# Compact keys for three attentions: projected for 512 tokens at once, split by TensorE and ScalarE, stored to DRAM and placed by DMA

## The chip, the cores and the metric

The kernel runs on one core of one Trainium2 chip. The metric is device time in microseconds (us) of one execution, the median of several; less is better.

## What is computed

Four layers, each a cross attention over a context of 8 x 128 tokens and then a feed-forward block, on x of 8 x 128 x 128 in float32. The change touches the keys of the attentions of layers 1, 2 and 3; layer 0 has the context itself as keys.

```python
x = x + _L0_xattn_ref(_layernorm(x), ctx, ctx)                 # heads of ctx itself
x = x + _L0_ffn_ref(_layernorm(x), w_gate, w_up, w_down)       # BitNet-style quantized rows
x = x + _L1_xattn_ref(_layernorm(x), ctx, ctx, wq, bq, wk, bk, wv, bv, wo, bo)
x = x + _L1_ffn_ref(_layernorm(x), ...)                        # 2 of 8 experts
x = x + _L2_xattn_ref(_layernorm(x), ctx, ...)                 # softmax over the 32 largest scores
x = x + _L2_ffn_ref(_layernorm(x), ...)                        # experts choose tokens
x = x + _L3_xattn_ref(_layernorm(x), ctx, ...)
x = x + _L3_ffn_ref(_layernorm(x), ...)
# in each attention with weights: 16 heads of 8
kh = _split_heads(ctx @ wk.T + bk)
scores = einsum('bhqd,bhkd->bhqk', qh, kh) / sqrt(8)
```

## The kernel before

The work runs in phases, with one instruction stream written out for each engine: attn0, bit0 (the feed-forward of layer 0), attn1, moe1 and attn2 together, ecr2 and ec2 (experts choose tokens), attn3, moe3. Each phase loops over the 8 blocks b of 128 tokens, software-pipelined; what order things have within a step is the order of the code of each engine, and engines wait for one another by semaphores (`s["xn"]`, `k_evac`, and so on).

A score matmul (`scores`, L835) covers 4 heads at once in fp32r: the queries are stacked as a high and a low part in 4 groups of 32 partitions (`q_st`), and the keys lie in `k_st`, a stack with each head's 8 rows in 4 partition groups and zeros elsewhere. So the keys must be projected, split into a high part (rounded to fp32r) and the rest, and set into the stack with zeros around them.

Before, that is done block by block, for layers 1, 2 and 3:

- `project_keys(i, b, ...)` (L784): four 128-column fp32 matmuls with weights replicated over the partition groups (`wk_rep`), into one PSUM bank. For layer 1 in bit0 at the end of each step (L1213), for layer 2 in attn1 (at g = 1 of a step), for layer 3 in ecr2 (L1281).
- `evacuate_keys` (L1473): four ScalarE instructions with a bias, into `k_raw`.
- `split_keys` (L555, L559): two GpSimd instructions that leave the high part in some partition groups of `k_part` and the rest in others. In bit0 GpSimd's step has the split of block b-1 ahead of `scale_of` (L565), the power that gives the rstd of block b+2.
- Layer 1's keys are set into the stack by ScalarE with a mask per head (`place_keys`, L1451, four instructions of 512 columns per block), in bit0 and in the first steps of attn1. Layer 2's go by 32 transfers from `k_part` on SyncE's queue (L485), when attn1 has read its last scores. Layer 3's are masked by ScalarE and VectorE (L1451, L2412) in ec2 and early in attn3.

bit0's step on VectorE is `quantize_input` of the next block (L1883 first), the gated product of this one (L2247), statistics, the add of the block before (L2260), and the quantized row of this one (L1966, L2270). On TensorE it is `bit_turn`, `outer` of the block before (L1192), `bit_inner` of the next (L916), the transposes of the quantized row (L1210), and `project_keys`. On ScalarE a copy, SiLU of the next block (L1523), the copy of the transposed row (L1709), `evacuate_keys`, and `place_keys`.

SyncE's queue issues every transfer in the order of the code: the placements for layer 0 (`place_first`, L437), some 60 small loads, the weights of moe1, then `place_keys(2)`, which waits for the split.

Of the kernel before, what the change touches and what calls it, by code (L numbers as in the profile page):

```python
# [6 lines left out]
B = 8  # L7
P = 128
D = 128
NH = 16  # L10
DK = D // NH
# [104 lines left out]
def build(nc, a, out):  # L116
    with ExitStack() as ctx:
# [35 lines left out]
        wk_rep = sb("wk_rep", [P, 3, NG, NPART, GW])  # L153
        wv_T = sb("wv_T", [P, 3, D])
        wo_T = sb("wo_T", [P, 3, D])
        bq_rep = sb("bq_rep", [P, 3, NG])
        bk_rep = sb("bk_rep", [P, 3, NG])
# [161 lines left out]
        k_masked = sem("k_masked")  # L319
        k_ps = sem("k_ps")  # L320
        k_evac = sem("k_evac")
        k_upper = sem("k_upper")
        k_split = sem("k_split")
        k_placed = sem("k_placed")
# [83 lines left out]
        KEY_PHASES = ["attn0", "attn1", "attn2", "attn3"]  # L408
# [5 lines left out]
        def _(sp):  # L414
# [61 lines left out]
            def place_keys(i):  # L476

                for half in range(2):
                    sp.wait_ge(k_split, B * (i - 1) + HB * (half + 1))

                    sp.wait_ge(s["s_ps"], of(KEY_PHASES[i - 1], "s_ps", B - 1, NG))
                    for part in range(NPART):
                        for j in range(GH):
                            lo = GW * part + DK * j
                            sp.dma_start(  # L485
                                k_st[lo:lo + DK, j, :, HB * half:HB * (half + 1), :]
                                .rearrange("p g b k -> p g (b k)").bitcast(F32),
                                k_part[lo:lo + DK, :, HALF * half:HALF * (half + 1)].bitcast(F32)).then_inc(k_placed, 16)


# [8 lines left out]
            place_keys(2)  # L499
# [24 lines left out]
        def _(pool):  # L524
# [26 lines left out]
            def split_keys(i, b, p):  # L551

                part = k_part[:, :, bass.ds(b * P, P)]
                hold(pool, k_evac, b + (B * i + 1))
                pool.tensor_tensor(part, k_raw[:, p, :, :], low_rows[:, :].unsqueeze(2).to_broadcast([P, NG, P]), ALU.mult)\  # L555
                    .then_inc(k_upper, 1)

                hold(pool, k_upper, b + (B * (i - 1) + 1))
# [1999 lines left out]
```

## Time and profile before

| What | us |
|---|---|
| Runs | 814.74, 809.34, 810.88 |
| Median | 810.88 |
| Profiled execution | 813.74 |
| its span, first to last instruction | 811.7 |
| TensorE busy / VectorE / ScalarE / GpSimd | 622.3 / 597.9 / 548.3 / 348.0 |

Busy time is the sum over instructions of an engine; the rest of the span it waits. In the chain of waits each step is followed back from the last instruction to what released it. By the timelines attn0 lasts to about 106 us, bit0 from there to about 157, attn1 to about 247, moe1 with attn2 to about 535, the choice of tokens to about 612, attn3 to about 687 and moe3 to the end.

### The profile page before, as it was taken

The numbers are of one execution on the slowest core, as the hardware profiler recorded it, in microseconds if no ns is written. First come the engines' busy times: TensorE is split into PE (matmuls) and PEld (weight loads), VectorE is DVE, ScalarE is ACT, GpSimd is POOL, SyncE is SP. The second block draws the span as 40 slices with busy tenths as digits, with TensorE's granted clock in tenths as the row PEclk, the third lists the DMA queues.
The fourth block names the chain that finished last, engine by engine and source line by source line (L and its number), as shares of the span: only waits on it lengthen the run. The fifth ranks groups of instructions, "written<-read, shape, count | busy, mean of one in ns | idle before, by whom it ended". The sixth has DMA issues, their size and how long they took to land.

```text
span 811.7 us, 16524 instructions
## 1 busy us (share of the span) xinstructions
PE 622.3 (77%) x5301; PEld 519.5 (64%) x5304; DVE 597.9 (74%) x2609; ACT 548.3 (68%) x1232; POOL 348.0 (43%) x418
## 2 busy tenths in 40 slices
PE   6766855579988967777777844365888898999998
PEld 5544544457668956666666632154786566999998
DVE  8964898667853699999999999958746787343342
ACT  7563747788954678788878843134575887788775
POOL 5631224556632476777767756529003431000000
PEclk9796975779998999999999975566898999999999
DMA  4233700000033000000000030000042000000000
GB/s 130 27 33 43 212 0 1 0 1 2 1 59 47 2 2 1 2 2 1 2 1 2 2 85 19 2 0 1 2 115 95 1 1 2 5 5 4 8 4 8
DMA packets 34324, 18.89 MB, mean 23 GB/s; under 512 B 12038, under 2 KB 30526, under 8 KB 34239
## 3 DMA queue, kind: packets, MB, share of 16 engines
q1 hardware_dynamic: 34239, 17.84, 9.5%
q8 instruction: 43, 0.70, 0.4%
q14 instruction: 42, 0.34, 0.1%
HBM read 13.64 MB, written 0.52 MB: 17 GB/s over the span
## 4 chain that ended last, share of the span: by engine, by line
DVE 43%; PE 36%; ACT 9%; issue 6%; POOL 6%; DVEq 0%; POOLq 0%; ACTq 0%
DVE sb_shared L2190 17%; DVE sb_v L2181 12%; PE bank L1246 7%; PE bank L1254 7%; PE bank L926 3%; PE bank L937 3%; PE bank L835 2%; POOL sb_q_st L597 2%; PE bank L1063 2%; PE bank L784 2%; ACT sb_p_sb L1531 1%; DVE sb_p_sb L2053 1%; DVE sb_shared L2341 1%; DVE sb_ec_top L2338 1%; POOL sb_q_st L594 1%
## 5 line engine op out<-in xcount | busy, mean ns | idle before, releaser
L2190 DVE MATCH_REPLACE8 sb_shared<-sb_v,sb_shared 128x128 f32<-128x128 f32 x512 | 135.4, 276 | 0.0
L2181 DVE MAX8 sb_v<-sb_shared 128x8 f32<-128x128 f32 x512 | 110.6, 278 | 3.0 <-ACT sb_shared L1626 0.3
L565 POOL TENSOR_TENSOR sb_rstd<-sb_ve,sb_minus_half 128x1 f32<-128x1 f32 x48 | 27.1, 568 | 169.9 <-DVE sb_ve L1878 163.4
L1092 PE MATMUL bank<-sb_w,sb_hT 128*128 128x128 f32 x512 | 70.4, 281 | 30.2 <-ACT sb_id_rep L1635 30.1
L1730 ACT ACTIVATE sb_k_part<-bank,sb_b_col 128x128 f32<-128x128 f32 x256 | 70.8, 390 | 26.6 <-PE bank L1246 26.4
L1092 PEld LDWEIGHTS bank<-sb_w,sb_hT 128*128 128x128 f32 x512 | 63.7, 194 | 34.6 <-ACT sb_hT L1604 34.1
L2045 DVE TENSOR_REDUCE sb_mx<-bank 128x4 f32<-128x512 f32 x96 | 65.4, 682 | 17.5 <-PE bank L835 17.1
L1537 ACT COPY sb_pt_sb<-bank 128x512 f32<-128x512 f32 x96 | 57.0, 594 | 27.7 <-PE bank L926 25.6
L2286 DVE SCALAR_TENSOR_TENSOR sb_x_res<-bank,sb_gates,sb_x_res 128x128 f32<-128x128 f32 x64 | 22.5, 351 | 72.0 <-PE bank L1254 72.0
L1063 PE MATMUL bank<-sb_ctx_tok,sb_w 128*128 128x128 f32 x512 | 71.4, 285 | 1.4 <-DVE sb_x_res L2090 1.4
L835 PE MATMUL bank<-sb_k_st,sb_q_st 128*128 128x512 f32 x96 | 49.9, 520 | 26.3 <-issue 12.7
L2053 DVE TENSOR_TENSOR sb_p_sb<-bank,sb_mx 128x512 f32<-128x512 f32 x96 | 65.9, 686 | 5.0
L1246 PE MATMUL bank<-sb_xnT,sb_w 128*128 128x128 f32 x512 | 68.9, 278 | 0.0
L1063 PEld LDWEIGHTS bank<-sb_ctx_tok,sb_w 128*128 128x128 f32 x512 | 65.0, 199 | 4.1 <-issue 4.0
L1254 PE MATMUL bank<-sb_w,sb_k_part 128*128 128x128 f32 x512 | 67.1, 275 | 0.0
L1531 ACT ACTIVATE sb_p_sb<-sb_p_sb 128x512 f32<-128x512 f32 x96 | 61.8, 646 | 2.4 <-DVE sb_p_sb L2053 2.2
L1246 PEld LDWEIGHTS bank<-sb_xnT,sb_w 128*128 128x128 f32 x512 | 62.2, 192 | 1.1
L594 POOL TENSOR_TENSOR sb_q_st<-sb_qb,sb_one 128x512 fp32r<-128x512 f32 x24 | 25.0, 1042 | 88.0 <-ACT sb_qb L1490 51.2
L926 PE MATMUL bank<-sb_ident,sb_p_sb 128*128 128x128 f32 x384 | 62.0, 287 | 0.3 <-ACT sb_p_sb L1531 0.3
L1254 PEld LDWEIGHTS bank<-sb_w,sb_k_part 128*128 128x128 f32 x512 | 62.1, 192 | 0.0
L926 PEld LDWEIGHTS bank<-sb_ident,sb_p_sb 128*128 128x128 f32 x384 | 50.1, 147 | 9.2 <-issue 3.0
L629 POOL TENSOR_TENSOR sb_x_res<-sb_x_res,sb_id_rep 128x128 f32<-128x128 f32 x64 | 29.3, 458 | 56.7 <-ACT sb_id_rep L1635 56.6
(323 smaller groups left out, 1563.2 us busy)
## 6 DMA issues: line engine op xcount, KB each, us to landing
sb_w<-in_L_ffn_w SPq DMA_DIRECT2D x16, 256.0 KB, 5.7
sb_w<-in_L_ffn_W SPq DMA_DIRECT2D x16, 256.0 KB, 4.9
sb_k_st<-sb_k_part SPq DMA_DIRECT2D x48, 64.0 KB
sb_w<-in_L_ffn_W_down SPq DMA_DIRECT2D x2, 456.0 KB
sb_w<-in_L_ffn_W_up SPq DMA_DIRECT2D x1, 682.0 KB
sb_ctx_tok<-in_ctx SPq DMA_DIRECT2D x1, 512.0 KB, 4.3
sb_x_res<-in_x SPq DMA_DIRECT2D x1, 512.0 KB, 5.6
sb_k_st<-sb_k_part SPq DMA_DIRECT2D x16, 32.0 KB
```

The lines of the kernel that those rows point to most:

```text
L835: pe.matmul(S_BANK[g % 2][:, :], q_st[:, p, P * g:P * (g + 1)], k_st[:, :, g, bass.ds(b, 1), :].rearrange("p j b k -> p j (b k)"), start=T ...
L926: ins = pe.transpose(PT_BANK[g % 2][:, P * j:P * (j + 1)], p_sb[:, g, j, :], ident[:, :])
L1063: ins = pe.matmul(H2_BANK[e % 2][:, P * c:P * (c + 1)], w1[:, e, P * c:P * (c + 1)], m_xnT[:, b, :], start=True, stop=True)
L1092: ins = pe.matmul(Y_BANK[1][:, 0:D], hT[:, e % 2, c, :], w2[:, e, c, :], start=(c == 0), stop=(c == NC - 1))
L1246: ins = pe.matmul(S_BANK[e % 4][:, P * c:P * (c + 1)], w1[:, e, P * c:P * (c + 1)], xnT[:, p, :], start=True, stop=True)
L1254: ins = pe.matmul(Y_BANK[e3 % 2][:, 0:D], hT3[:, e3 % 4, c, :], w2[:, e3, c, :], start=(c == 0), stop=(c == NC - 1))
L1531: act.activation(flat, flat, ACT.Exp, scale=C).then_inc(s["p"], 1)
L1730: ins = act.activation(hT3[:, e % 4, c, :], S_BANK[e % 4][:, P * c:P * (c + 1)], ACT.Gelu, bias=b1_col[:, e, c:c + 1])
L2045: return own.mark(dve.tensor_reduce(mx[:, g, :], scores, AX, ALU.max))
L2053: dve.tensor_tensor(p_sb[:, g, :, :], scores, mx[:, g, :].unsqueeze(2).to_broadcast([P, GH, P]), ALU.subtract).then_inc(s["sx"], 1)
L2181: found[j] = own.mark(dve.max(v8[:, r, j, rnd, :], src[:, r, j, :]))
L2190: taken[j] = own.mark(dve.match_replace(sel[:, r, j, :], v8[:, r, j, rnd, :], src[:, r, j, :], TAKEN))
```

## The change

Keys of layers 1, 2 and 3 are projected in six units, in steps 0 to 5 of bit0. A unit u is layer u // 2 and half u % 2 of the tokens: one 512-column matmul with the plain transposed weights (`unit_keys`, at the end of TensorE's step), ScalarE's high half of it rounded into `k_part` (`unit_high`), then in the next step TensorE projects again and subtracts the high half with a negated identity (`unit_rest`), and ScalarE writes the low half (`unit_low`). SyncE stores each unit to a DRAM tensor `key_parts`, and 16 transfers per half bring layer 1's keys into the stack before attn1; `k_part` is loaded back for layer 3, and layer 2's keys are placed in halves during attn1. Projection, evacuation and GpSimd's split go from bit0, attn1 and ecr2, and the masked copies of layer 1 go from ScalarE. The three weights that stay (`wkvo_T`) are copied by one ScalarE instruction per layer in place of six. The scores wait for the transfers.

```diff
-        wk_rep = sb("wk_rep", [P, 3, NG, NPART, GW])
+        wkvo_T = sb("wkvo_T", [P, 3, 3, D])
+        neg_ident = sb("neg_ident", [P, P])
+        key_parts = nc.dram_tensor("key_parts", [3, 2, P, T], F32, kind="Internal").ap()
+        UNITS = 6
+        def key_unit(u):
+            return k_part[:, u % 4, 0:HALF], k_part[:, u % 4, HALF:T]
...
@@ SyncE
-                    small(bk_rep[rows, i, :], a[k].rearrange("(g h) -> h g", h=GW))
+                small(bk_col[:, i:i + 1], a[k].rearrange("(d o) -> d o", o=1))
+            def store_keys(u):
+                sp.wait_ge(kc_low, u + 1)
+                half = u % 2
+                sp.dma_start(key_parts[u // 2, :, :, HALF * half:HALF * (half + 1)].rearrange("h d t -> d h t"),
+                             k_part[:, u % 4, :].rearrange("p (h t) -> p h t", h=2).bitcast(F32)).then_inc(kc_out, 16)
...
-            place_keys(2)
+            for u in range(2):
+                store_keys(u)
+                sp.wait_ge(kc_out, 16 * (u + 1))
+                if u == 0:
+                    sp.wait_ge(s["s_ps"], of("attn0", "s_ps", B - 1, NG))
+                place_keys(1, u, k1_half[u])
+            for u in range(2, UNITS):
+                store_keys(u)
+            sp.wait_ge(kc_out, 16 * UNITS)
+            for part in range(NPART):
+                sp.dma_start(k_part[GW * part:GW * (part + 1), :, :].bitcast(F32),
+                             key_parts[2, part % 2, :, :].rearrange("(g f) t -> f g t", g=NG)).then_inc(k3_loaded, 16)
+            for half in range(2):
+                sp.wait_ge(s["s_ps"], of("attn1", "s_ps", HB * (half + 1) - 1, NG))
+                place_keys(2, half, k2_placed)
@@ GpSimd
-            def split_keys(i, b, p):
...
-                        split_keys(1, b - 1, 1 - p)
...
-            pool.wait_ge(k_placed, 16 * PLACES * 2 + 1)
-            for b in range(B):
-                split_keys(3, b, b % 2)
@@ TensorE
+            def unit_keys(u):
+                if u >= 1:
+                    pe.wait_ge(kc_low, u)
+                half = u % 2
+                pe.matmul(A_BANK[:, :], wk_T[:, u // 2, :], ctxT[:, HALF * half:HALF * (half + 1)],
+                          start=True, stop=True).then_inc(kc_ps, 1)
+            def unit_rest(u):
+                pe.wait_ge(kc_high, u + 1)
+                half = u % 2
+                pe.matmul(A_BANK[:, :], wk_T[:, u // 2, :], ctxT[:, HALF * half:HALF * (half + 1)],
+                          start=True, stop=False)
+                pe.matmul(A_BANK[:, :], neg_ident[:, :], key_unit(u)[0].bitcast(F32), start=False, stop=True)\
+                  .then_inc(kc_rest, 1)
...
+                    if ph == "attn1" and b % HB == 0:
+                        pe.wait_ge(k1_half[b // HB], 16 * PLACES)
+                    if ph == "attn3":
+                        pe.wait_ge(k_masked, b + 1)
+                        pe.wait_ge(k3_first, b + 1)
...
-                                pe.wait_ge(k_evac, 3 * B)
+                                pe.wait_ge(s["qb"], of(ph, "qb", B - 1))
...
-                                pe.wait_ge(k_placed, 16 * PLACES * 2 * layer + 1)
+                                pe.wait_ge(k2_placed, 16 * PLACES * 2)
...
+                    if 1 <= b <= UNITS:
+                        unit_rest(b - 1)
...
-                            pe.wait_ge(k_evac, b + B)
-                        project_keys(1, b, A_BANK)
+                    if b < UNITS:
+                        unit_keys(b)
...
-                for b in range(B):
-                    project_keys(3, b, bank[6 + b % 2], b + (B * 3 - 1))
@@ ScalarE
+            def unit_high(u):
+                act.wait_ge(kc_ps, u + 1)
+                if u >= 4:
+                    act.wait_ge(kc_out, 16 * (u - 3))
+                act.activation(key_unit(u)[0], A_BANK[:, :], ACT.Identity, bias=bk_col[:, u // 2:u // 2 + 1])\
+                   .then_inc(kc_high, 1)
+            def unit_low(u):
+                act.wait_ge(kc_rest, u + 1)
+                act.activation(key_unit(u)[1], A_BANK[:, :], ACT.Identity, bias=bk_col[:, u // 2:u // 2 + 1])\
+                   .then_inc(kc_low, 1)
...
-                            evacuate_keys(2, b - 1, 1 - p, A_BANK)
...
-                        if g in (1, 3) and ph == "attn1" and isinstance(b, int) and b == 0:
-                            place_keys(1, B - 2 + g // 2)
...
-                        evacuate_keys(1, b, p, A_BANK)
+                    if b < UNITS:
+                        unit_high(b)
...
-                for part in range(NPART):
-                    act.copy(wk_rep[:, layer, :, part, :], wt[:, 1, :, :])
-                act.copy(wv_T[:, layer, :], bank[2 + layer][:, 2 * D:3 * D])
-                return act.copy(wo_T[:, layer, :], bank[2 + layer][:, 3 * D:4 * D])
+                return act.copy(wkvo_T[:, layer, :, :].rearrange("p m i -> p (m i)"), bank[2 + layer][:, D:4 * D])
```

TensorE, one step in the middle of bit0, before: `sb_xq` is the quantized input row (`bit_turn`), `sb_hT` stands for the ternary weights that share its memory (first `outer`, then `bit_inner`), `sb_pt_sb` for the quantized row of the block that is transposed.

```order
L908 MATMUL bank<-sb_ident_b,sb_xq 128x128
L1192 MATMUL bank<-sb_hT,sb_pt_sb 128x128 x4
L916 MATMUL bank<-sb_hT,sb_xqT 128x512 x2
L1210 MATMUL bank<-sb_ident_b,sb_pt_sb 128x128 x4
L784 MATMUL bank<-sb_ctxT,sb_wk_rep 128x128 x4
```

The same step in the changed kernel (its line numbers are its own; L805 is `unit_keys`, L812 and L814 are `unit_rest`):

```order
L928 MATMUL bank<-sb_ident_b,sb_xq 128x128
L1204 MATMUL bank<-sb_hT,sb_pt_sb 128x128 x4
L812 MATMUL bank<-sb_ctxT,sb_wkvo_T 128x512
L814 MATMUL bank<-sb_k_part,sb_neg_ident 128x512
L936 MATMUL bank<-sb_hT,sb_xqT 128x512 x2
L1224 MATMUL bank<-sb_ident_b,sb_pt_sb 128x128 x4
L805 MATMUL bank<-sb_ctxT,sb_wkvo_T 128x512
```

The four key matmuls at the step's end become one of the same 512 columns, and two more of 512 columns now stand ahead of the next block's `bit_inner`.

ScalarE, the end of bit0 and the first instructions of attn1, before (L1473 evacuates keys, L1451 masks them, L1490 evacuates queries, L1531 is the first softmax of attn1):

```order
L1473 ACTIVATE sb_k_raw<-bank,sb_bk_rep 128x128 x4
L1451 ACTIVATE sb_k_st<-sb_k_part,sb_head_mask 128x4x128 x2
L1479 COPY sb_xnT<-bank 128x128
L1451 ACTIVATE sb_k_st<-sb_k_part,sb_head_mask 128x4x128 x2
L1490 ACTIVATE sb_qb<-bank,sb_bq_rep 128x128 x4
L1479 COPY sb_xnT<-bank 128x128
L1709 COPY sb_pt_sb<-bank 128x512
L1473 ACTIVATE sb_k_raw<-bank,sb_bk_rep 128x128 x4
L1490 ACTIVATE sb_qb<-bank,sb_bq_rep 128x128 x4
L1451 ACTIVATE sb_k_st<-sb_k_part,sb_head_mask 128x4x128 x2
L1531 ACT_TABLE_LOAD
```

The same place in the changed kernel, from `unit_high` and `unit_low` of unit 5 on (L1478, L1484; L1489 copies what is transposed, L1500 evacuates queries, L1541 is the softmax):

```order
L1478 ACTIVATE sb_k_part<-bank,sb_bk_col 128x512
L1530 COPY sb_xqT<-bank 128x128
L1484 ACTIVATE sb_k_part<-bank,sb_bk_col 128x512
L1533 ACTIVATE sb_shared<-bank,sb_deq 128x512
L1713 COPY sb_pt_sb<-bank 128x512
L1489 COPY sb_xnT<-bank 128x128
L1500 ACTIVATE sb_qb<-bank,sb_bq_rep 128x128 x4
L1489 COPY sb_xnT<-bank 128x128
L1713 COPY sb_pt_sb<-bank 128x512
L1500 ACTIVATE sb_qb<-bank,sb_bq_rep 128x128 x4
L1541 ACT_TABLE_LOAD
```

No key instruction stands any more between the last unit and the softmax; four evacuations of 128 columns twice, and masked copies, stood there before.

SyncE after the weights of moe1, in the changed kernel; before, 32 rows of `sb_k_st<-sb_k_part` (L485) stood here alone. What is stored is read back by the rows behind it, in this order.

```order
L487 DMA key_parts<-sb_k_part 128x2x512
L497 DMA sb_k_st<-key_parts 8x4x512 x16
L487 DMA key_parts<-sb_k_part 128x2x512
L497 DMA sb_k_st<-key_parts 8x4x512 x16
L487 DMA key_parts<-sb_k_part 128x2x512 x4
L519 DMA sb_k_part<-key_parts 32x4x1024 x4
L497 DMA sb_k_st<-key_parts 8x4x512 x32
```

Six stores, 32 placements for layer 1, four loads and 32 placements for layer 2 are issued by SyncE one after the other, where 32 placements were.

## Rows read from the trace of the kernel before

**Rows 1.** Windows: stretch; its length; busy us (count) per engine; TensorE clock; DMA share.

```profile
40.00:60.00 20.00, 12.97 (x130) 8.86 (x128) 14.12 (x32) 14.14 (x29) 8.64 (x10) 0.99 0.30 30
...
112.70:119.20 6.50, 3.97 (x22) 2.74 (x20) 5.84 (x18) 2.57 (x7) 2.96 (x3) 0.50 0.00 1
...
200.00:220.00 20.00, 19.74 (x195) 14.45 (x190) 17.90 (x41) 18.08 (x47) 13.16 (x14) 1.00 0.01 2
```

**Rows 2.** Chain of waits in bit0: start us, us, engine, what is written, line, count.

```profile
112.32 0.61 PE bank L1210 x4
112.92 1.83 PE bank L784 x8
114.77 1.15 ACT sb_k_raw L1473 x4
...
118.58 0.61 POOL sb_rstd L565
```

**Rows 3.** Timeline of VectorE, bit0: start us, us, line, operation, [idle before <-releaser].

```profile
111.83 0.43 DVE L2270 TENSOR_SCALAR sb_pt_sb<-sb_shared 128x512 bf16<-128x512 f32 x1
112.17 0.34 DVE L1883 TENSOR_SCALAR sb_xn<-sb_x_res,sb_mv,sb_rstd 128x128 f32<-128x128 f32 x1
...
119.22 0.35 DVE L1883 TENSOR_SCALAR sb_xn<-sb_x_res,sb_mv,sb_rstd 128x128 f32<-128x128 f32 x1 [0.43 <-POOL sb_rstd L565]
...
123.94 1.37 DVE L2270 TENSOR_SCALAR sb_pt_sb<-sb_shared 128x512 bf16<-128x512 f32 x1
...
151.84 0.76 DVE L1883 TENSOR_SCALAR sb_xn<-sb_x_res,sb_mv,sb_rstd 128x128 f32<-128x128 f32 x2
...
162.87 0.68 DVE L2045 TENSOR_REDUCE sb_mx<-bank 128x4 f32<-128x512 f32 x1
```

**Rows 4.** Timeline of TensorE, bit0's own inner matmuls at half clock.

```profile
116.13 1.03 PE L916 MATMUL bank<-sb_hT,sb_xqT 128*128 128x512 bf16 x2 [0.86 <-ACT sb_xqT L1520]
```

**Rows 5.** Costliest groups on the page: busy us, mean ns, idle before, releaser.

```profile
L1537 ACT COPY sb_pt_sb<-bank 128x512 f32<-128x512 f32 x96 | 57.0, 594 | 27.7 <-PE bank L926 25.6
```

**Rows 6.** Chain of waits, end of bit0 and attn1.

```profile
155.42 1.22 ACT sb_k_st L1451 x2
...
168.70 1.70 ACT sb_k_st L1451 x3
...
194.16 0.89 PE bank L784 x8
...
202.37 0.89 PE bank L784 x8
```

**Rows 7.** Timeline of VectorE, attn1 (first row) and attn3: first maximum, residual adds.

```profile
189.76 0.32 DVE L2090 TENSOR_TENSOR sb_x_res<-sb_x_res,sb_t_row 128x128 f32<-128x128 f32 x1
...
617.68 0.69 DVE L2045 TENSOR_REDUCE sb_mx<-bank 128x4 f32<-128x512 f32 x1 [0.30 <-PE bank L835]
...
643.11 0.28 DVE L2090 TENSOR_TENSOR sb_x_res<-sb_x_res,sb_t_row 128x128 f32<-128x128 f32 x1
...
658.72 0.28 DVE L2090 TENSOR_TENSOR sb_x_res<-sb_x_res,sb_t_row 128x128 f32<-128x128 f32 x1
```

**Rows 8.** Timeline of TensorE, end of attn1 and the first scores of attn2.

```profile
236.12 0.66 PE L870 MATMUL bank<-sb_ident,sb_shared 128*128 128x128 f32 x4 [1.40 <-ACT sb_k_raw L1473]
...
273.26 0.47 PE L1072 MATMUL bank<-sb_k_st,sb_q_st 128*128 128x512 f32 x1 [0.48 <-POOL sb_q_st L621]
```

**Rows 9.** Timelines of SyncE's queue and TensorE in attn0: layer 0's placements, scores behind.

```profile
53.29 11.64 SPq L437 DMA_DIRECT2D sb_k_st<-sb_k_part  x16
...
68.69 0.77 PE L835 MATMUL bank<-sb_k_st,sb_q_st 128*128 128x512 f32 x1 [12.65 <-issue]
```

**Rows 10.** Transfers by issue: KB, median us from issue to landing.

```profile
sb_ctx_tok<-in_ctx SPq DMA_DIRECT2D x1, 512.0 KB, 4.3
```

**Rows 11.** Windows, the choice of tokens.

```profile
540.00:570.00 30.00, 18.12 (x106) 15.52 (x106) 25.70 (x64) 11.87 (x36) 22.89 (x18) 0.67 0.00 1
```

More of the change, by code:

```diff
@@ L498, in _ @@
                 sp.dma_start(w2[:, e, :, :], a["L1_ffn_w2"][e].rearrange("(c p) d -> p c d", p=P)).then_inc(ld_moe1, 16)
-            place_keys(2)
+            for u in range(2):
[7 more added lines that the diff above has]
+            sp.wait_ge(kc_out, 16 * UNITS)
+            for part in range(NPART):
+                sp.dma_start(k_part[GW * part:GW * (part + 1), :, :].bitcast(F32),
[3 more added lines that the diff above has]
+                place_keys(2, half, k2_placed)
             sp.wait_ge(s["y_ps"], of("moe1", "y_ps", B - 1, E))
@@ L699, in step @@
                                            ALU.pow).then_inc(m_rstd, 1)
-                    if next_keys and has(-1):
-                        if isinstance(b, int) and b == 1:
-                            pool.wait_ge(k_masked, B)
-                        split_keys(2, b - 1, 1 - p)
                     if has(1):
@@ L1401, in first_keys @@
                     pe.wait_ge(ctxT_ready, 2)
-                project_keys(0, b, bank[7 - 2 * (b % 2)], b - 1 if b >= 2 else None)
+                project_keys(b, bank[7 - 2 * (b % 2)], b - 1 if b >= 2 else None)
             first_keys(0)
@@ L1458, in place_rest, with evacuate_keys @@
                 act.wait_ge(selT_ps, 2 * E)
-                place_keys(3, b, 2, GH)
-            def evacuate_keys(i, b, p, bk):
-                hold(act, k_ps, b + (B * i + 1))
-                if isinstance(b, int) and b < 2 and i < 2:
-                    if i == 1:
-                        act.wait_ge(k0_split, 2)
-                elif i > 0:
-                    hold(act, k_split, b + (B * (i - 1) - 1))
-                if i == 0:
-                    act.copy(raw_keys(b).rearrange("p g k -> p (g k)"), bk[:, :]).then_inc(k_evac, 1)
-                else:
-                    for g in range(NG):
-                        ins = act.activation(k_raw[:, p, g, :], bk[:, P * g:P * (g + 1)], ACT.Identity,
-                                             bias=bk_rep[:, i - 1, g:g + 1])
-                    ins.then_inc(k_evac, 1)
+                place_keys(b, 2, GH)
+            def evacuate_keys(b, bk):
+                act.wait_ge(k_ps, b + 1)
+                act.copy(raw_keys(b).rearrange("p g k -> p (g k)"), bk[:, :]).then_inc(k_evac, 1)
+            def unit_high(u):
[8 more added lines that the diff above has]
+                   .then_inc(kc_low, 1)
             def copy_input(ph, b, p, at=A_BANK[:, 0:P]):
@@ L1692, in step, with rest @@
                 def step(b, p, has):
-                    def place(j0, j1):
-                        if has(-2) and has(0):
-                            place_keys(1, b - 2, j0, j1)
+                    def rest():
+                        if 1 <= b <= UNITS:
+                            unit_low(b - 1)
                     if has(1):
-                        bit_front(ph, b + 1, 1 - p, lambda: place(0, 2))
+                        bit_front(ph, b + 1, 1 - p, rest)
                     else:
@@ L1755, in choose_tokens @@
                 act.copy(x_parts[:, 1, :], x_rest).then_inc(x_mid, 1)
-                for b in range(B):
-                    evacuate_keys(3, b, b % 2, bank[6 + b % 2])
             def expert_choice(ph):
@@ L1821, in copy_projections @@
                 act.wait_ge(w_ready, layer + 1)
-                wt = bank[2 + layer][:, :].rearrange("p (m g f) -> p m g f", m=4, g=NG)
-                for part in range(NPART):
-                    act.copy(wk_rep[:, layer, :, part, :], wt[:, 1, :, :])
-                act.copy(wv_T[:, layer, :], bank[2 + layer][:, 2 * D:3 * D])
-                return act.copy(wo_T[:, layer, :], bank[2 + layer][:, 3 * D:4 * D])
+                return act.copy(wkvo_T[:, layer, :, :].rearrange("p m i -> p (m i)"), bank[2 + layer][:, D:4 * D])
             first_keys(0)
```

102 lines of the change are left out of this document (37 added, 65 removed).

## The prediction

> **What bounds the kernel now.** I read the windows first (which stretch is bound by what, and at which TensorE clock), then the chain of waits through the stretches that the change touches, then the timelines of VectorE, TensorE and SyncE, and last the transfers.
>
> Through bit0 the chain does not stay on one engine. The windows show 6.5 us per block there, VectorE busy 5.84 of them, TensorE at half clock (0.50, the lower of its two levels, 1.2 GHz) [rows 1]. The chain of waits leaves VectorE at the end of a block and goes through the key work: four transposes on TensorE, the key projection 1.83, its evacuation on ScalarE 1.15, then GpSimd's two split instructions, and behind them, in GpSimd's own order, the small rstd that VectorE's next block needs [rows 2]. VectorE shows it twice: it waits 0.43 for rstd at 119.22, and its last cast takes 1.37 beside GpSimd's split (123.94) against 0.43 where no split runs (111.83) [rows 3].
>
> In attn1 the same work stands in the chain again: ScalarE's masked copies of keys (1.70 for three at 168.70), and 0.89 of TensorE's key projection in each step of 8.21 (194.16 to 202.37) [rows 6]. Behind attn1 the next consumer of these keys isn't held by them: the first scores of attn2, at 273.26, wait for GpSimd's query split and not for a transfer [rows 8].
>
> **The change part by part.** All of it is reckoned at the profiled execution, 813.74 us (span 811.7); the median of the runs shown is 810.88, 2.86 below it, and the saving is taken off the median.
>
> *A. The six full blocks of bit0 (b = 1 to 6).* They run from 112.17 to 151.84, 39.7 us [rows 3]. Without GpSimd's splits VectorE has its own work alone: from 119.22 to 123.94 is 4.72, and 0.34 later the next block can begin, as it does from 111.83 to 112.17 [rows 3]: 5.06 per block. Six of them and 0.6 for the extra statistics of the sixth are 31.0, so 8.7 less, if nothing else is late.
>
> What may be late next is the new chain TensorE, ScalarE, TensorE, which closes once per block: transposes, projection of a unit, ScalarE's high half, two more 512-column matmuls, then bit0's own two matmuls. A 512-column fp32 projection is what the four old 128-column ones are: 1.83 at half clock [rows 2], 0.89 at full [rows 6]. So a unit costs 5.5 us of TensorE at half clock and 2.7 at full, where before it cost 1.83. ScalarE's evacuation of 512 columns in one instruction is not in the trace for Identity; it is bounded by the 0.59 of a 512-column copy [rows 5] and the 1.15 of the old four [rows 2], and I take 0.59, the same shape. Half clock: 0.66 from VectorE's end to the projection + 1.83 + 0.59 + 3.66 + 1.03 for bit0's two matmuls [rows 4] = 7.8 per block. Full clock: about 0.4 + 0.89 + 0.59 + 1.78 + 0.5 = 4.2, below VectorE's 5.06. So the clock decides. At half clock TensorE would have almost no idle time, and in this trace a TensorE busy 19.74 of 20 us, or 12.97 of 20, had the clock at 1.00 and 0.99 [rows 1]; at full clock it would be busy some 3.9 of 5.06. I take the clock to rise after the first block: that block costs 7.8 instead of 5.06, of which VectorE, which starts its own block early, hides some 0.8, so 2.0 lost. A = −6.7; bounds −8.7 and, with all six at half clock, 46.8 − 39.7 = +7.1.
>
> The Trainium skill ("TensorE: Matmul & The Clock Gate", section on psum-queue depth-cycling) says that a TensorE which pauses often between groups of matmuls swings between the two clocks; the new loop is of that kind, all units going through one bank. No row here shows this loop; that rule would favour rival 1 below.
>
> *B. From bit0 to attn1.* From VectorE's last block (151.84) to its first row maximum of attn1 (162.87) it takes 11.0 [rows 3]. The projection and evacuation of block 6's keys (1.83 + 1.15 [rows 2]) and two masked copies (1.22 [rows 6]) stand in the chain there, 4.2 together. Next late is then ScalarE's copy of block 6's quantized row, 0.59 [rows 5], and the four bf16 matmuls behind it, 0.3 at full clock (half of the 0.61 of four bf16 transposes [rows 2]). B = −3.3; bounds −4.2 and 0.
>
> *C. First steps of attn1.* First maximum to the first residual add: 162.87 to 189.76 [rows 3, 7], 26.9. The same loop in attn3, without a projection of keys but with as many masked copies on ScalarE in its first steps, takes 617.68 to 643.11, 25.4 [rows 7]. After the change neither is there. Ends: −1.5, and another 8 × 0.57 [rows 6] = 4.5 below that; the nearest row is attn3's loop, so C = −2.9.
>
> *D. The next five steps.* 8.21 each [rows 6] against 7.8 in attn3 (643.11 to 658.72, two steps [rows 7]): 5 × 0.4 = −2.0. If the 0.89 were bare in each it would be −4.5. The value lies near attn3's row, since that loop has been timed. D = −2.5.
>
> *E. End of attn1.* The routing transposes waited 1.40 for ScalarE's evacuation of block 7's keys, behind a projection [rows 8] that is in the chain with 0.89 [rows 6]; both go. E = −2.3; bounds −2.3 and −1.4.
>
> *F. The new waits.* SyncE now stores unit 0, waits, issues 16 placements, stores unit 1, and so on, in order. Unit 0 is complete about 119.8. The store (512 KB to DRAM) is not in the trace; a load of 512 KB lands in 4.3 [rows 10]: 124.2. Sixteen placements of 64 KB took 11.64 to issue and were there 15.4 after the first issue (53.29 to 68.69 [rows 9]); from DRAM I take the same. So half 0 of attn1's keys lands about 139.6, and its first scores come about 151: 11 us of room. Store 1 goes out about 135.9 and lands 140.2 to 143; unit 5, which overwrites its rows, would write them about 140.7, so ScalarE may wait up to 2.4, and the copy of the last input stands behind it in ScalarE's queue; some 0.85 of slack. F = +0.5; bounds 0 and +1.5. Half 1 lands about 158, needed at step 4 of attn1, about 184. The last 16 placements for attn2 start at the last scores of attn1 as 32 did before, with more than 40 us to go [rows 8].
>
> *At no cost.* Key work between attn2 and the expert choice (32 matmuls, 32 evacuations, 16 GpSimd splits): VectorE's search is busy 25.70 of those 30 us [rows 11] and bounds them; if that cover were gone, GpSimd's 22.89 would be next, and it goes too. Fewer weight copies at the start and fewer small loads: TensorE waits 12.65 at 68.69 for the placements of layer 0's keys [rows 9], which the change does not touch, and all of it is before that. The attn3 waits now written in its scores are for masks made before they are asked.
>
> Sum: −6.7 − 3.3 − 2.9 − 2.5 − 2.3 + 0.5 = **−17.2**. 813.74 becomes 796.5; from the median, 810.88 − 17.2 = **793.7**.
>
> **The rivals.** *1. The clock stays low in bit0.* For it: it is half there now, at 6.5 us per block [rows 1]. Against it: TensorE would hardly rest. A turns from −6.7 to +7.1, the rest as above: 810.88 − 3.4 = 807.5. *2. Slower: the placements from DRAM are slow.* Sixteen of them have 0.96 us each from first issue to landing [rows 9]. At 1.7 each (151 − 124 over 16) attn1's first scores begin to wait. At 2.5 half 0 lands 16 late, and half 1, stored and placed after it, some 15 later still: +31 − 17 = +14, 825. For it: 8-partition pieces, a round trip through DRAM in one in-order queue; against it: the issue, 0.73 each, sets the pace of the old ones. *3. The chain of units is the bound at full clock too* (semaphore steps between TensorE and ScalarE, three per unit): bit0 keeps its 6.5 per block, A = 0: 810.88 − 10.5 = 800.4.
>
> **How the numbers follow.** This measurement can tell about 1%, 8.1 us. The forecast has 0.66, rival 3 0.15, rival 1 0.13, rival 2 0.06. The forecast's own range is 787 to 800: A at −8.7, C at −6.0 and D at −4.5 give 786.6; two low blocks (A −4.0), half of B and C at −1.5 give 799.5. It and rival 3 are faster by over 1% (below 802.8), 0.81; rival 1 is within 1%, 0.13; rival 2 is slower, 0.06. The range for all, 787 to 807, takes in rival 3 and reaches up to rival 1.
>
> **What would show it.** Right: bit0's blocks at about 5.1 with clock 1.00 from the second or third on; VectorE's cast at 0.43 in every block; no rstd wait; the attn1 loop at 7.7 to 7.8; attn2 and all behind it as long as before. Wrong: clock 0.50 through bit0 and blocks of 7 to 8; TensorE's first scores of attn1 waiting for a transfer; ScalarE held at unit 5 for more than 2.4; or a longer stretch after attn2.

## The result, and the profile after

The changed kernel took 791.75 us (median of 4 runs, 788.94 to 794.95), the kernel before 812.55 in the same rounds: a ratio of 0.9753, interval 0.972 to 0.9787. That is 20.8 saved where 17.2 was forecast, and 791.75 where 793.7 was. In a second set of rounds the changed kernel had 0.9725 (0.9697 to 0.9753), 789.85.

The profiled execution has a span of 787.1 against 811.7. To see what belongs to the change and what to the execution, both kernels were profiled a second time (810.7 and 791.4). The table cuts the four traces at the same instructions of VectorE: the first `xn` of block 1 and the joint one of the last two inputs [rows 3], the first maximum of attn1 [rows 3], the first, sixth and eighth residual add of attn1 [rows 7], the first instruction of attn2's search, the end of the span. Each cell is a difference of two such starts. The forecast's F (+0.5, a wait of ScalarE in bit0) has no row of its own; it would stand in A or B.

| Stretch (us) | before | before, 2nd | changed | changed, 2nd | change of the means | forecast |
|---|---|---|---|---|---|---|
| start to bit0's block 1 | 112.17 | 110.99 | 109.14 | 111.79 | -1.1 | 0 |
| A: six blocks of bit0 | 39.67 | 39.47 | 31.24 | 32.05 | -7.9 | -6.7 |
| B: bit0 to attn1 | 11.03 | 11.96 | 8.36 | 9.70 | -2.5 | -3.3 |
| C: first steps of attn1 | 26.89 | 28.14 | 22.37 | 22.36 | -5.2 | -2.9 |
| D: next five steps | 40.39 | 40.36 | 37.43 | 37.39 | -3.0 | -2.5 |
| E: end of attn1 | 16.12 | 14.84 | 11.26 | 11.25 | -4.2 | -2.3 |
| attn1 to attn2's search | 28.11 | 27.76 | 28.97 | 28.76 | +0.9 | 0 |
| search to the end | 537.32 | 537.18 | 538.33 | 538.10 | +1.0 | 0 |

The changes of the means add up to −22.0.

The last rows of VectorE's timeline before that the table needs beside those shown:

```profile
230.15 0.28 DVE L2090 TENSOR_TENSOR sb_x_res<-sb_x_res,sb_t_row 128x128 f32<-128x128 f32 x1
...
246.27 0.29 DVE L2090 TENSOR_TENSOR sb_x_res<-sb_x_res,sb_t_row 128x128 f32<-128x128 f32 x1
...
274.38 0.87 DVE L2181 MAX8 sb_v<-sb_shared 128x8 f32<-128x128 f32 x4 [0.27 <-ACT sb_shared L1626]
```

VectorE's timeline of the changed kernel, same columns:

```profile
109.14 0.34 DVE L1883 TENSOR_SCALAR sb_xn<-sb_x_res,sb_mv,sb_rstd 128x128 f32<-128x128 f32 x1
...
113.81 0.43 DVE L2270 TENSOR_SCALAR sb_pt_sb<-sb_shared 128x512 bf16<-128x512 f32 x1
114.15 0.34 DVE L1883 TENSOR_SCALAR sb_xn<-sb_x_res,sb_mv,sb_rstd 128x128 f32<-128x128 f32 x1
...
116.38 0.75 DVE L2247 SCALAR_TENSOR_TENSOR sb_shared<-bank,sb_deq,sb_shared 128x512 f32<-128x512 f32 x1 [0.49 <-ACT sb_shared L1533]
...
140.38 0.60 DVE L1883 TENSOR_SCALAR sb_xn<-sb_x_res,sb_mv,sb_rstd 128x128 f32<-128x128 f32 x2
...
148.74 0.68 DVE L2045 TENSOR_REDUCE sb_mx<-bank 128x4 f32<-128x512 f32 x1
...
171.11 0.28 DVE L2090 TENSOR_TENSOR sb_x_res<-sb_x_res,sb_t_row 128x128 f32<-128x128 f32 x1
...
208.54 0.28 DVE L2090 TENSOR_TENSOR sb_x_res<-sb_x_res,sb_t_row 128x128 f32<-128x128 f32 x1
...
219.80 0.29 DVE L2090 TENSOR_TENSOR sb_x_res<-sb_x_res,sb_t_row 128x128 f32<-128x128 f32 x1
```

From 109.14 to 114.15 a block takes 5.01; the cast is at 0.43, no `xn` waits for rstd, and in the six blocks VectorE waits only once, 0.49 at 116.38. The windows of the changed kernel, cut at the casts, say at which clock (columns as in [rows 1]):

```profile
108.80:113.81 5.01, 4.28 (x13) 2.20 (x14) 4.74 (x20) 1.43 (x3) 0.54 (x1) 0.51 0.00 2
113.81:119.40 5.59, 5.09 (x20) 2.10 (x19) 4.82 (x19) 2.59 (x5) 0.55 (x1) 1.00 0.25 94
119.40:124.41 5.01, 4.52 (x19) 1.89 (x18) 4.74 (x20) 2.59 (x5) 0.54 (x1) 1.00 0.54 90
```

The first unit runs at half clock (0.51, the 1.2 GHz level), and from the second block on the clock is full, where it was half before [rows 1]. In the second profile the second block has 0.88 and takes 6.41, and the clock is full from the third on. SyncE's queue of the changed kernel, and ScalarE's row of unit 5, which writes over unit 1's place:

```profile
115.79 0.38 SPq L487 DMA_DIRECT2D key_parts<-sb_k_part  x1
118.56 5.44 SPq L497 DMA_DIRECT2D sb_k_st<-key_parts  x16
124.05 0.38 SPq L487 DMA_DIRECT2D key_parts<-sb_k_part  x1
135.06 5.43 SPq L497 DMA_DIRECT2D sb_k_st<-key_parts  x16
```

```profile
136.26 0.69 ACT L1478 ACTIVATE sb_k_part<-bank,sb_bk_col 128x512 fp32r<-128x512 f32 x1 [0.33 <-PE bank L805]
```

Store 1 has landed at 135.06, when the placements behind it go out; unit 5 is written at 136.26 and waits for TensorE alone. In the second profile the store landed at 134.00 and unit 5 was written at 139.72. The first scores of attn1 wait for GpSimd's query split and not for a transfer. At the end of attn1 a wait of 0.39 for ScalarE is left, where the kernel before had 1.40 [rows 8] and, ahead of it, 1.00. TensorE's timeline before, then of the changed kernel:

```profile
230.67 0.66 PE L957 MATMUL bank<-sb_ident,sb_oT_sb 128*128 128x128 f32 x4 [1.00 <-ACT sb_oT_sb L1543]
```

```profile
147.46 0.52 PE L855 MATMUL bank<-sb_k_st,sb_q_st 128*128 128x512 f32 x1 [1.08 <-POOL sb_q_st L610]
...
212.76 0.66 PE L977 MATMUL bank<-sb_ident,sb_oT_sb 128*128 128x128 f32 x4 [0.39 <-ACT sb_oT_sb L1553]
...
220.35 3.75 PE L1076 MATMUL bank<-sb_ctx_tok,sb_w 128*128 128x128 f32 x16 [1.72 <-DVE sb_x_res L2090]
```

### The profile page after: what moved, and what is told of

It is laid out like the page before. It is cut to its first block, busy times and chain, and to the rows that moved or that the text cites. A ratio compares the mean times of both kernels' runs of the same rounds, so it can differ in the third digit from the quotient of the medians.

```text
span 787.1 us, 16026 instructions
## 1 busy us (share of the span) xinstructions
PE 606.1 (77%) x5148; PEld 495.6 (63%) x5148; DVE 584.7 (74%) x2609; ACT 508.7 (65%) x1101; POOL 293.6 (37%) x372
## 4 chain that ended last, share of the span: by engine, by line
DVE 45%; PE 33%; ACT 7%; POOL 5%; SPq 5%; issue 4%; DMA 0%; DVEq 0%; POOLq 0%; ACTq 0%
DVE sb_shared L2190 17%; DVE sb_v L2181 13%; PE bank L1259 7%; PE bank L1267 7%; SPq L444 3%; SPq L437 2%; POOL sb_q_st L610 2%; DVE sb_p_sb L2053 2%; PE bank L946 2%; PE bank L1076 2%; POOL sb_q_st L607 2%; ACT sb_qb L1500 2%; ACT sb_p_sb L1541 2%; DVE sb_shared L2341 1%; DVE sb_ec_top L2338 1%
## 5 line engine op out<-in xcount | busy, mean ns | idle before, releaser
L2286 DVE SCALAR_TENSOR_TENSOR sb_x_res<-bank,sb_gates,sb_x_res 128x128 f32<-128x128 f32 x64 | 22.4, 351 | 72.0 <-PE bank L1267 72.0
L1541 ACT ACTIVATE sb_p_sb<-sb_p_sb 128x512 f32<-128x512 f32 x96 | 61.5, 642 | 8.0 <-DVE sb_p_sb L2053 7.8
```

The source lines that it names most:

```text
L1541: act.activation(flat, flat, ACT.Exp, scale=C).then_inc(s["p"], 1)
```

## The experiments

**Both kernels again.** No edit.

> The kernel before, unchanged, a second profile. After the change everything from the fifth block of attn0 on stands 3.0 us earlier, though I had given that part nothing. If that is the change's (fewer weight copies and small loads ahead of the second placement of layer 0's keys), this profile repeats the first: the placement's first issue at 53.3, the row maximum behind it at 69.5, both within 0.5. If it is only how executions of one kernel differ, they move by 1 us or more.

> The changed kernel, unchanged, a second profile. In the first one the stretch from the last residual add of attn1 to the end of attn2's search took 1.9 longer than before, and attn0's wait for its second placement was 9.4. If that is how executions differ, this one shows other numbers there (27.8 to 28.3 to the search, 247.6 for it; 8 to 13 for the wait) and the same, within 0.2, from bit0's second block to the last scores of attn1: blocks of 5.01, steps of 7.71, and 10.2 to 11.3 for the end. Rival: the 1.9 is given back by the change, and stands here again.

VectorE's wait in attn0, before (second profile) and changed (second profile):

```profile
68.13 0.69 DVE L2045 TENSOR_REDUCE sb_mx<-bank 128x4 f32<-128x512 f32 x1 [9.31 <-PE bank L835]
```

```profile
68.66 0.69 DVE L2045 TENSOR_REDUCE sb_mx<-bank 128x4 f32<-128x512 f32 x1 [11.39 <-PE bank L855]
```

With the first profiles that is 12.21 and 9.31 before, 7.96 and 11.39 changed. The row maximum moved by 1.4 between two executions of the kernel before and by 1.7 between two of the changed one, the other way: the 3.0 at the start belongs to the executions, and the forecast's zero there stands. The blocks of 5.01 and the steps of 7.70 came again; the second block and stretch B, expected within 0.2, differ by 0.8 and 1.3. The rival of the second text held, against my theory: the 1.9 behind attn1 stands in both profiles of the changed kernel, and in neither of before. The last experiment takes it up.

**GpSimd's split of layer 1's keys on one element** (kernel before).

```diff
-                part = k_part[:, :, bass.ds(b * P, P)]
+                n, w = (1, 1) if i == 1 else (NG, P)
+                part = k_part[:, 0:n, bass.ds(b * P, w)]
```

> The kernel before, with GpSimd's split of layer 1's keys in bit0 done on one element per partition (those keys are left out; semaphores, projection and evacuation stay). My theory says that GpSimd's two instructions are what stretches a block of bit0 (rstd stands behind them, VectorE's cast beside them): what is left is 0.66 + 1.83 + 1.15 + two short instructions and rstd, some 4.6, under VectorE's 5.0, so blocks of 5.0 to 5.2 and 8 us less, 804. Rival: the projection at half clock on TensorE and its evacuation hold the block: blocks stay at 6 or more, and the time is 809 to 812. The granted clock in bit0 stays at 0.50 in both.

803.71 us, 0.9892 (0.9856 to 0.9928). A block of it, from cast to cast:

```profile
120.03:125.20 5.17, 3.08 (x18) 2.63 (x17) 4.83 (x19) 3.69 (x9) 1.25 (x4) 0.69 0.01 3
```

Five blocks take 5.01 to 5.18 from cast to cast, the one with the extra statistics 6.41; the six by the table's cut are 31.97 (110.18 to 142.15), against 39.57 before and 31.65 changed. That is nearly all of A, with projection, evacuation and masked copies still in place, and the clock at 0.50 to 0.69 (0.50 throughout was expected). So GpSimd's two instructions were the stretch of bit0, through rstd behind them and VectorE's cast beside them. The second split and the cast, in the kernel before:

```profile
117.18 1.32 POOL L559 TENSOR_TENSOR sb_k_part<-sb_k_raw,sb_k_part 128x512 fp32r<-128x512 f32 x1
...
117.41 1.37 DVE L2270 TENSOR_SCALAR sb_pt_sb<-sb_shared 128x512 bf16<-128x512 f32 x1
```

For the cast, the Trainium skill ("SBUF — State Buffer", section "SBUF: two separate sides") says that GpSimd instructions share one pair of ports with VectorE instructions in a two-port mode (or with two SBUF inputs): whichever starts first holds the pair whole, and the other waits. The rows agree: the cast takes 1.37 and ends 0.28 after the split does, and it takes 0.43 without one. That the cast is in such a mode no row here shows.

**Less and more of the units in bit0** (changed kernel): the two remainder matmuls left out, or done twice.

```diff
-                pe.matmul(A_BANK[:, :], wk_T[:, u // 2, :], ctxT[:, HALF * half:HALF * (half + 1)],
-                          start=True, stop=False)
-                pe.matmul(A_BANK[:, :], neg_ident[:, :], key_unit(u)[0].bitcast(F32), start=False, stop=True)\
-                  .then_inc(kc_rest, 1)
+                pe.sem_inc(kc_rest, 1)
```

> The changed kernel without the two matmuls of 512 columns that make a unit's remainder in bit0 (the low halves of all keys are left out; ScalarE's second evacuation stays). TensorE then works some 2.9 instead of 5.0 per block. My theory: a block's pace is VectorE's, 5.0, at either clock (at half clock 0.66 + 1.83 + 0.69 + 1.03 = 4.2): bit0 takes what it takes with them, within 0.5 us; whether the granted clock stays at 1.00 is open. Rival: the pace rests on a busy TensorE; without these matmuls the clock falls to 0.50 and blocks go to 6 or more, +6 us.

> The changed kernel with each unit's two remainder matmuls done twice in bit0 (same result). TensorE's chain of a block is 4.67 where nothing else holds it (117.7 to 122.4), 0.34 under VectorE's 5.01; 2.15 more make it 6.8. My theory: blocks of 6.8, 6 times 1.8, +11 us, 802. Rival: the chain has more room than that (TensorE idles for VectorE in most blocks): blocks of 6.2 or less, +7 or less.

Left out: 787.75, 0.9708 (0.9681 to 0.9734), 4.0 under the first median of the changed kernel and 2.1 under the second. Doubled: 798.33, 0.9834 (0.9808 to 0.986), 6.6 and 8.5 over them. Windows of two blocks of the one, then of a block of the other:

```profile
114.05:119.06 5.01, 2.38 (x13) 0.93 (x13) 4.74 (x19) 3.02 (x6) 0.54 (x1) 1.00 0.48 145
119.06:124.07 5.01, 3.55 (x13) 1.55 (x13) 4.73 (x20) 2.53 (x5) 0.54 (x1) 0.66 0.68 128
```

```profile
128.40:134.78 6.38, 5.88 (x22) 2.58 (x21) 4.82 (x19) 2.58 (x5) 0.54 (x1) 1.00 0.60 92
```

Without the remainder the clock swings from block to block and a block takes 5.01 all the same: the pace is VectorE's. The rule cited in the prediction (the Trainium skill, "TensorE: Matmul & The Clock Gate", section on psum-queue depth-cycling) describes such a swing, with a loss of throughput, for a kernel that cycles through banks. Here the swing costs nothing, and with all the matmuls there is none: 1.00 in every block from the second or third on.

With the remainder twice a block is 6.38, between the 6.8 of the theory and the 6.2 of the rival. TensorE's chain sets it. ScalarE's rows, in the changed kernel and with the remainder twice, from one unit's high half to the next (L1478, L1479), with the low half between:

```profile
121.65 0.69 ACT L1478 ACTIVATE sb_k_part<-bank,sb_bk_col 128x512 fp32r<-128x512 f32 x1 [0.16 <-PE bank L805]
...
124.41 0.69 ACT L1484 ACTIVATE sb_k_part<-bank,sb_bk_col 128x512 fp32r<-128x512 f32 x1 [1.92 <-PE bank L814]
...
126.31 0.69 ACT L1478 ACTIVATE sb_k_part<-bank,sb_bk_col 128x512 fp32r<-128x512 f32 x1 [0.16 <-PE bank L805]
```

```profile
132.36 0.69 ACT L1479 ACTIVATE sb_k_part<-bank,sb_bk_col 128x512 fp32r<-128x512 f32 x1 [0.16 <-PE bank L805]
...
136.84 0.69 ACT L1485 ACTIVATE sb_k_part<-bank,sb_bk_col 128x512 fp32r<-128x512 f32 x1 [3.64 <-PE bank L815]
...
138.75 0.69 ACT L1479 ACTIVATE sb_k_part<-bank,sb_bk_col 128x512 fp32r<-128x512 f32 x1 [0.16 <-PE bank L805]
```

From high half to high half it is 4.66 in the changed kernel, while TensorE makes up for the slow first unit, and 6.39 here. ScalarE's wait for the remainder grew by 1.72 (1.92 to 3.64). So the two added matmuls cost 1.72 and not the 2.15 that I had added up from their durations, which overlap; and 6.38 less 1.72 is 4.66, the 4.67 of this expectation. The chain is longer than the forecast's 4.2, and 0.35 under VectorE's 5.01.

**The key work back in attn1** (changed kernel): four matmuls per step, then these and ScalarE's four evacuations, with the semaphores of before.

```diff
+                        if g == 1 and ph == "attn1" and has(-1):
...
+                            for k in range(NG):
+                                ins = pe.matmul(A_BANK[:, P * k:P * (k + 1)], id_rep[:, k, :, :].rearrange("p a f -> p (a f)"),
+                                                ctxT[:, bass.ds((b - 1) * P, P)], start=True, stop=True)
```

> The changed kernel, with four matmuls of 128 columns put back in each step of attn1, where the key projection stood before (nobody reads the result; no evacuation). If TensorE bounds the loop, the 0.98 stands bare in each of 8 steps: +7 to 8 us, 799, and steps of 8.7. If most of it is hidden, as my term D had it (0.4 per step, with the evacuation), +3 or less, 795 at most, steps of 8.1.

> The changed kernel with the four matmuls in each step of attn1 and ScalarE's four evacuations of them, as before the change; no split, no masked copies. My theory: with both, the end of attn1 is back at 16 us (two waits of TensorE for ScalarE, 1.0 and 1.4), the middle steps at 8.2, and of the 12.3 that terms C, D and E gave some 9 to 10 are gone, 801. Rival: ScalarE's part is hidden, and this run takes what the one with the matmuls alone takes, within 1 us; the rest of the gain then was GpSimd's split and the masked copies.

794.37, 0.9766 (0.972 to 0.9811), and 795.3, 0.9787 (0.9748 to 0.9826). By the same cuts:

| Stretch (us) | changed (means) | matmuls back | and evacuations back | before (means) |
|---|---|---|---|---|
| C | 22.37 | 22.70 | 21.57 | 27.52 |
| D | 37.41 | 39.01 | 39.92 | 40.38 |
| E | 11.26 | 12.25 | 14.92 | 15.48 |

The matmuls were mostly hidden, as term D had it: 0.3 per step (8.0 against 7.71) in the middle. The two medians are 0.9 apart, which was the rival's sign, but the stretches say otherwise: with the evacuations D and E are 3.6 longer together and C 1.1 shorter. D and E are then nearly what they were before; E by TensorE's two waits for ScalarE, in the second kernel:

```profile
210.78 0.66 PE L979 MATMUL bank<-sb_ident,sb_oT_sb 128*128 128x128 f32 x4 [1.01 <-ACT sb_oT_sb L1565]
...
216.23 0.66 PE L892 MATMUL bank<-sb_ident,sb_shared 128*128 128x128 f32 x4 [1.40 <-ACT sb_k_raw L1601]
```

My theory fell for C: nothing of it came back, so the total was 795 and not 801, and something else held attn1's first steps.

**Masked copies of blocks 6 and 7 on one element** (kernel before).

```diff
+                if i == 1 and b >= B - 2:
+                    ins = act.activation(k_st[:, 0, 0, b, 0:1], k_part[:, 0, b * P:b * P + 1], ACT.Copy,
+                                         scale=head_mask[:, 0:1])
+                    j0 = j1
```

> The kernel before, with ScalarE's masked copies of layer 1's blocks 6 and 7, which stand in the first step of attn1, made on one element (those keys are left out). Term C measured -4.5 to -4.9 where I had -2.9, and neither the run with GpSimd's split of layer 1 reduced (26.7) nor the one with the key work put back (21.6) touched that stretch. My theory now: those eight copies are C; they stand in ScalarE's order ahead of the first weights of attn1, and the stretch from the first row maximum to the first residual add falls from 26.9 to 22 to 23, 4 to 5 us less in all, 808. Rival: GpSimd's splits of blocks 7 and of layer 2, or a clock of 0.81 there, hold it: 25 or more, and the time within 2 us of before.

809.26, 0.9974 (0.9958 to 0.9989): 2.1 less, where 4 to 5 were expected. C is 23.57, between the theory's 22 to 23 and the rival's 25:

```profile
161.03 0.68 DVE L2049 TENSOR_REDUCE sb_mx<-bank 128x4 f32<-128x512 f32 x1
...
184.60 1.18 DVE L2094 TENSOR_TENSOR sb_x_res<-sb_x_res,sb_t_row 128x128 f32<-128x128 f32 x1
```

The eight copies are 3.3 to 4.6 of C's 5.2, by which profile of before it is held against; the second one, which has the same B (11.96, here 11.95) and nearly the same clock in C's first 9 us (0.62, here 0.63), gives the 4.6. The 1.2 that is left to 22.4 was not tried; the stretch still has GpSimd's split of block 7 and two key projections. Why the median moved by less than the stretch (0.9 to 3.4 by its interval) stays open.

**Room of the placements from DRAM** (changed kernel): the first half placed twice, the second time after the first has landed.

```diff
                 place_keys(1, u, k1_half[u])
+                if u == 0:
+                    sp.wait_ge(k1_half[0], 16 * PLACES)
+                    place_keys(1, u, k1_half[u])
```

> The changed kernel with the 16 placements of layer 1's first half done twice, the second time after the first has landed. The first scores of attn1 stand at 147.5, the second time lands by about 146, so they would not wait. But store 1 is queued behind: it lands at 135.06 now, 1.2 before ScalarE writes unit 5 over its rows, and then some 10 to 11 later. My theory (the wait that term F named): ScalarE is held at unit 5 for 9 to 10, with it the last inputs of bit0, +8 us, 800. Rival: placements from DRAM have room, 0 to +1.

803.25, 0.9901 (0.9874 to 0.9928). SyncE's queue and ScalarE at unit 5:

```profile
118.56 21.63 SPq L497 DMA_DIRECT2D sb_k_st<-key_parts  x32
140.23 0.38 SPq L487 DMA_DIRECT2D key_parts<-sb_k_part  x1
150.99 5.43 SPq L497 DMA_DIRECT2D sb_k_st<-key_parts  x16
```

```profile
151.05 0.69 ACT L1481 ACTIVATE sb_k_part<-bank,sb_bk_col 128x512 fp32r<-128x512 f32 x1 [15.13 <-DMA key_parts<-sb_k_part]
```

ScalarE is held 15.13, longer than the 9 to 10 expected, and the kernel loses 11.5 against the first median of the changed kernel, 13.4 against the second. The mechanism is the one that term F named. Of the 21.63 the last 5.44 are the second issue, so sixteen placements are there 16.2 after their first issue, 0.8 more than the 15.4 of those from SBUF [rows 9].

**Two other orders of SyncE's transfers** (changed kernel). First, the second placement of layer 0's keys goes out ahead of 20 small loads; then also store 1 ahead of the first placements from DRAM.

```diff
+            sp.wait_ge(k0_late, HB)
+            sp.wait_ge(k0_zero, 3)
+            sp.wait_ge(k0_wiped, 2)
+            place_first(HB, B, k0_half)
             for e in range(E):
                 small(b1_col[:, e, :], a["L3_ffn_b1"][e].rearrange("(c p) -> p c", p=P))
```

> The changed kernel with one edit outside the change: SyncE issues the second placement of layer 0's keys ahead of 20 small loads (9.9 us of issue), so at about 44.0, when GpSimd's last late split is done, and not at 51.35. TensorE waits 8.0 for it in attn0 now. My theory: the wait shrinks by 6 to 7 and all behind it moves up as much: 785. Rival: what comes next (the clock, which falls in that wait, or the loads put off) takes half of it back: 788 or more.

> The changed kernel with the earlier placement of layer 0's keys and one more edit: store 1 goes out ahead of the first 16 placements from DRAM, not behind them. Store 1 then lands some 3 us after it goes out, 13 before ScalarE writes unit 5 over its rows (1.2 now), and the first half lands 2 to 3 later, some 10 before attn1's first scores. My theory: no time either way, 779 within 3, as there is no wait to remove; the room is what is gained. Rival: the later half makes the first scores wait, +2 or more.

779.07, 0.9605 (0.9575 to 0.9635), and 777.74, 0.9599 (0.9566 to 0.9632). SyncE's queue in the first:

```profile
44.02 11.66 SPq L444 DMA_DIRECT2D sb_k_st<-sb_k_part  x16
```

The long wait in attn0 is gone (0.80 for VectorE, at 59.77). Block 1 of bit0 starts at 101.96, 7.2 before the first profile of the changed kernel, near the 6 to 7 expected. The whole gain is larger: 12.7 against the first median and 10.8 against the second, 10.2 by the profiles' spans, of which the table's two last rows are 2.3. But term F's wait is there: store 1, out at 117.12, landed at 129.33, and ScalarE's unit 5 waited for it, some 0.1 longer than for TensorE alone:

```profile
129.39 0.69 ACT L1478 ACTIVATE sb_k_part<-bank,sb_bk_col 128x512 fp32r<-128x512 f32 x1 [0.42 <-DMA key_parts<-sb_k_part]
```

The second order gains no time clear of the noise, as expected. It does gain room: store 1 has landed when the placements go out at 114.28, 13.0 before ScalarE writes unit 5 at 127.28:

```profile
106.81 5.08 SPq L487 DMA_DIRECT2D key_parts<-sb_k_part  x2
114.28 11.66 SPq L497 DMA_DIRECT2D sb_k_st<-key_parts  x32
```

**TensorE kept busy before moe1** (on the last kernel): matmuls that nobody reads in its two idle times.

```diff
+                    pe.matmul(PT_BANK[0][:, P * (k % 4):P * (k % 4 + 1)], ident[:, :], ident[:, :], start=True, stop=True)
```

> The kernel with both reordered placements, and 26 matmuls of 128 columns that nobody reads put into TensorE's two idle times at the end of attn1 (14 where it waits 1.89 for the routing masks, 12 where it waits 1.40 for the last residual add). Both profiles of the changed kernel show a clock of 0.50 for some 6 us behind these waits, and 28.8 to 29.0 from the last residual add to attn2's search, where the kernel before has 27.8 and 28.1. If the idle time is what lowers the clock, it stays at 1.00 through moe1's first matmuls, which take 1.9 for 16 and not 3.75, and the stretch falls to 25 to 26: 775. Rival: the clock falls all the same, or the fillers put off the routing; then 27.8 or more and 777.7 or above.

777.66, 0.9582 (0.9554 to 0.9609). The windows from attn1's last residual add on, before, changed and with the fillers, and TensorE's rows of the last:

```profile
246.27:252.77 6.50, 5.95 (x36) 5.99 (x37) 3.69 (x19) 1.72 (x4) 1.89 (x3) 0.64 0.54 80
```

```profile
219.80:226.30 6.50, 5.95 (x28) 5.98 (x29) 3.70 (x19) 1.56 (x3) 1.43 (x2) 0.50 0.01 1
```

```profile
209.53:216.03 6.50, 6.50 (x60) 6.50 (x60) 3.70 (x19) 2.08 (x4) 1.89 (x3) 1.00 0.01 2
```

```profile
205.47 3.29 PE L887 MATMUL bank<-sb_ident 128*128 128x128 f32 x28
...
209.00 2.84 PE L887 MATMUL bank<-sb_ident 128*128 128x128 f32 x24
211.68 1.95 PE L1081 MATMUL bank<-sb_ctx_tok,sb_w 128*128 128x128 f32 x16
```

The clock did stay at 1.00 (0.66 in the same kernel without fillers) and moe1's first 16 matmuls took 1.95, not 3.75. But the time is that without fillers: they were too long, 3.29 and 2.84 for idle times of 1.89 and 1.40, and moe1 began 1.6 later, nearly what the clock gave (the stretch to the search is 27.72, without fillers 27.96). A fill of half the length was not tried.

## Why the prediction was right, and where its steps missed

The total came nearer than its terms: C and E gave 4.2 more than forecast, B and the stretch behind attn1 2.7 less. That these partly offset one another was luck.

*A, right in mechanism, -7.9 for -6.7.* GpSimd's split was the stretch, VectorE's 5.01 is the new pace, and the clock rose after the first block. Mis-sized was what that first block costs: 2.0 in the forecast, 0.58 (5.59 for 5.01) and 1.4 (6.41) measured; a unit ends in `bit_inner` of the next block, and VectorE asks for that only some 2 us into the block (it waits at 116.38, in the block from 114.15). Too short was the chain at full clock, 4.2 for the 4.67 measured, which cost nothing as VectorE's 5.01 is longer. The ground given for the rise of the clock, a busy TensorE, does not stand in the rows named for it: 12.97 busy of 20 at 0.99 is nearly the share of 3.97 of 6.5 at 0.50 [rows 1]. The later runs agree with it: without the remainder matmuls the clock swings, with them or with fillers it stays at 1.00.

*B, -2.5 for -3.3.* Within its bounds, but no run takes its three terms apart, and the clock is a rival that none excludes: before, B is 11.03 at a clock of 0.84 and 11.96 at 0.55; changed, 8.36 at 0.94 and 9.70 at 0.75. Full it is in neither profile of the changed kernel (0.91 and 0.82 in the last 5.3 before the first maximum).

*C, the largest miss, -5.2 for -2.9.* The value lies within the bounds given. The choice between them went by attn3's loop as the nearest row; that loop carries masked copies of its own, so it could not show what their absence is worth. The kernel before without eight of these copies shows 3.3 to 4.6 for them.

*D, -3.0 for -2.5.* Right: the projection was mostly covered (1.6 over the five steps when put back), and ScalarE's evacuation added to it (0.9).

*E, outside its bounds, -4.2 for -2.3.* The step named the wait of 1.40 and a projection of 0.89. It missed that the evacuation of the block before held ScalarE too, and with it the copy of the products, for which TensorE waited 1.00 (230.67). The experiment with key work back gives 1.0 for the matmuls and 2.7 for the evacuations; its 14.92 is what the second profile of before has (14.84). The 16.12 of the first is 1.3 more, mostly in its last step (8.12 for 7.01), and two edited versions of before have 16.1 and 16.4; what that is stays open.

*F, 0 for +0.5.* No wait came in either profile, by 1.2 us in the first and 5.7 in the second. Store 1 went out at 124.05 and not at 135.9: unit 0 was complete 4.0 earlier, its store took 2.8 for 4.3, and sixteen issues from DRAM took 5.44 for 11.64. But behind these placements the store took 11.0 to land (6.5 in the second profile), where the step had 4.3 to 7; so the two misses worked against each other, and that no wait came was in part luck. In the kernel with the earlier placement the same store took 12.2, and ScalarE waited.

*At no cost.* Right for the key work behind attn2: from the end of its search to the end of the kernel it is 287.9 to 288.1 in both kernels. Not foreseen: 1.9 given back behind attn1, in both profiles, half of it beside a lower clock in moe1's first 6.5 us (0.50 and 0.53 for 0.64 and 0.74), half in attn2's search, where the clock is 0.58 and 0.56 for 4 us, 11 us into it (1.00 before). Six edited versions of the changed kernel without fillers do not show it (27.8 to 28.3 to the search), one does (28.8, with the same two stretches of low clock); why the one and not the other stays open.

*The rivals.* The first (clock low through bit0) fell by the windows. The second (slow placements) is wrong for the placements, there 16.2 after their first issue for the 15.4 taken; its sum has a slip, as at 2.5 each half 0 would land 13 late (124 + 40 for 151) and not 16. The third (the units as the bound) fell: the chain is 4.67 against 5.01, nearer than the forecast had it.

## What to carry to other kernels

A small instruction that everybody needs, queued behind bulk work on its engine, costs its consumers the bulk work: look at what stands ahead of it before looking at its own cost. Read the length of a chain from start to start: the durations of matmuls, added up, gave 2.15 where the chain grew by 1.72. A loop that serves as yardstick for another must be free of the very work that is to be removed. In a queue that runs in order, put a store whose buffer is reused soon ahead of transfers that have time; the room it gives shows in no median until it is gone.

## What the runs showed of the hardware

Sixteen DMAs of 8 partitions (64 KB each) took SyncE 5.44 to issue with DRAM as source and 11.65 with SBUF, and were there after 16.2 and 15.4. A store of 512 KB to DRAM landed within 2.8 of its issue alone (115.79 to 118.56). Behind sixteen placements it took 11.0 (124.05 to 135.06) in one profile of the changed kernel and 6.5 in the other (127.53 to 134.00). In bit0's loop the granted clock stayed at 1.00, from the second or third block on, with the units' remainder matmuls and went between 1.00 and 0.66 from block to block without them, at the same 5.01 per block.
